# The gate's token scale as a GpSimd multiply, the weight scale inside ScalarE's silu

**Profile.** How to read it: one execution, slowest core, us unless ns; L and a number is a source line. 1 busy time by engine, 2 the same in 40 slices (tenths; PEclk the granted TensorE clock), 3 DMA queues, 4 the chain that set the end, 5 groups by cost and what they waited for, 6 DMA issues and landing times.

```text
span 3045.8 us, 38015 instructions; the slowest of 8 cores (3022.7 to 3045.8 us)
## 1 busy us (share of the span) xinstructions
PE 2688.7 (88%) x12049; PEld 1197.8 (39%) x12080; DVE 1917.0 (63%) x2015; ACT 1638.9 (54%) x1964; POOL 511.9 (17%) x364
## 2 busy tenths in 40 slices
PE   3545521899999999999999999999999999999998
PEld 1112210344444444444444444444444444444443
DVE  3688986778777787768777777776452332432421
ACT  2677874666767766678888888886010100100000
POOL 1222100323222223223222222220000000000000
PEclk8777755899999999999999999999999999999999
DMA  9999999788788877788899898987962342342430
GB/s 317 328 318 317 329 328 341 214 222 213 216 214 229 215 214 226 208 215 232 236 231 240 227 243 230 234 229 222 277 201 86 112 138 83 120 129 83 129 99 28
DMA packets 264965, 645.38 MB, mean 212 GB/s; under 512 B 17920, under 2 KB 165424, under 8 KB 239680
## 3 DMA queue, kind: packets, MB, share of 16 engines
q1 hardware_dynamic: 173232, 523.29, 59.8%
q10 hardware_dynamic: 88608, 101.21, 11.9%
q0 software_dynamic: 2928, 18.44, 1.6%
HBM read 540.63 MB, written 102.24 MB: 211 GB/s over the span
## 4 chain that ended last, share of the span: by engine, by line
PE 63%; DVE 11%; DMA 10%; issue 8%; ACT 6%; SPq 1%; ACTq 1%; DVEq 0%; POOL 0%; POOLq 0%
PE pvg L668 35%; PE pvg L732 25%; DMA ring<-wgvt 5%; DVE wop L1021 3%; ACT ring L1411 2%; PE pvg L761 2%; DMA ring<-xq 1%; DVE sg L1042 1%; DVE ub L1054 1%; DMA ringb<-wgvt 1%; ACT sn L1430 1%; DVE stk L841 1%; SPq L513 1%; ACT ring L1266 1%; DVE Mx L1069 1%
## 5 line engine op out<-in xcount | busy, mean ns | idle before, releaser
L668 PE MATMUL pvg<-q,wop 128*128 128x512 f16 x4096 | 948.7, 380 | 7.6 <-ACT sn L1430 4.1
L1587 POOL TENSOR_SCALAR ring<-ring,wsc 128x1024 f32<-128x1024 f32 x254 | 419.1, 1654 | 1251.1 <-DMA ring<-wgvt 1104.0
L668 PEld LDWEIGHTS pvg<-q,wop 128*128 128x128 fp8e4 x4096 | 400.4, 98 | 494.3 <-issue 16.4
L1430 ACT COPY sn<-pvg 128x512 f32<-128x512 f32 x512 | 294.5, 582 | 281.0 <-PE pvg L668 247.1
L732 PE MATMUL pvg<-qob,Tb 128*128 128x512 fp8e4 x1920 | 417.2, 379 | 1.7 <-DMA qob<-qo_sp 1.7
L1504 ACT ACTIVATE pvg<-Ta 128x2048 f32<-128x2048 f32 x15 | 28.2, 1882 | 696.8 <-DVE Ta L1194 696.8
L668 PE MATMUL pvg<-Ta,wop 128*128 128x512 f16 x1536 | 362.8, 379 | 10.8 <-ACT sn L1430 10.0
L668 PE MATMUL pvg<-Tb,wop 128*128 128x512 f16 x1536 | 364.1, 380 | 1.4 <-ACT sn L1430 1.4
L732 PEld LDWEIGHTS pvg<-qob,Tb 128*128 128x128 bf16 x1920 | 188.0, 98 | 228.8 <-issue 3.4
L1042 DVE TENSOR_TENSOR sg<-pvg,sn 128x1024 f32<-128x1024 f32 x128 | 156.7, 1224 | 175.2 <-PE pvg L668 118.0
L1194 DVE SCALAR_TENSOR_TENSOR Ta<-pvg,c2c,Ta 128x2048 f32<-128x2048 f32 x15 | 35.2, 2350 | 347.4 <-PE pvg L732 347.4
(11 more groups left out here) (189 smaller groups left out, 2891.4 us busy)
## 6 DMA issues: line engine op xcount, KB each, us to landing
ring<-woutT SPq DMA_DIRECT2D x256, 512.0 KB, 5.8
ring<-wgvt SPq DMA_DIRECT2D x252, 512.0 KB, 7.5
ringb<-wgvt SPq DMA_DIRECT2D x67, 1024.0 KB, 10.4
u_sp<-ub ACTq DMA_DIRECT2D x128, 512.0 KB, 6.4
ring<-u_sp SPq DMA_DIRECT2D x128, 512.0 KB, 7.6
ring<-wgvt SPq DMA_DIRECT2D x61, 1024.0 KB, 10.4
res<-xn ACTq DMA_DIRECT2D x16, 1024.0 KB, 13.2
qo_sp<-qo_t ACTq DMA_DIRECT2D x128, 128.0 KB, 7.6
```

The costliest lines, as they stand in the source:

```text
L668: r = e.matmul(o, w[:, k * 128:(k + 1) * 128], m[:, k * TS:(k + 1) * TS], start=(first and k == 0), stop=(k == 7), skip_group_check=not first)
L1430: e.copy(out=snap_of(i), in_=bank(1 - n % 2, b)).then_inc(s_sn, 1)
L1587: e.tensor_scalar(out=a, in0=a, scalar1=wsc[:, 1:2], scalar2=MAGIC, op0=ALU.mult, op1=ALU.add).then_inc(s_ts, 1)
```

**Timings so far.**

| what | value |
|---|---|
| time, median of 3 runs | 3047.08 us (3043.47 to 3047.51) |
| profiled execution, own time | 3047.34 us |
| span of its slowest core (core 4) | 3045.8 us |
| spans of the 8 cores | 3022.7 to 3045.8 us |
| TensorE matmul busy | 2688.7 us (88%) |
| VectorE busy | 1917.0 us (63%) |
| ScalarE busy | 1638.9 us (54%) |
| GpSimd busy | 511.9 us (17%) |

**Reference program.**

```python
h  = x * rsqrt(mean(x * x) + EPS) * w_norm
gv = act_quant(h) @ weight_quant(w_gv).T      # 2 x 8192 outputs
value, gate = split(gv, 2)
u = value * silu(gate)
out = act_quant(u) @ weight_quant(w_out).T
x = layernorm(x + (x + out))
```

**Modification.** VectorE's multiply by both scales after the gate's add is taken out. GpSimd multiplies the sum by the token scales instead (`row_scale`), and the weights' scale becomes the `scale` operand of ScalarE's silu. In GpSimd's program, the `row_scale` of half `v=1` of a gate set stands ahead of the four weight-scaling steps of the value set that follows.

```diff
 # VectorE, combine(), gate sets
                 e.tensor_add(out=sgv, in0=p, in1=snv).then_inc(s_done, 1)
-                e.wait_ge(s_done, n + 1)
-                cc = c1b[:, q * TS:(q + 1) * TS].rearrange("p (b w) -> p b w", b=1).broadcast_to(
-                    (128, 2, TS))
-                o3 = sgv.rearrange("p (b w) -> p b w", b=2)
-                e.scalar_tensor_tensor(out=o3, in0=o3, scalar=wsc[:, 2:3], in1=cc, op0=ALU.mult,
-                                       op1=ALU.mult).then_inc(s_g, 1)
 # ScalarE, through(), gate sets
                 e.wait_ge(s_g, n_gate(n, v))
-                e.activation(out=two(sg, v), in_=two(sg, v), func=AF.Silu).then_inc(s_silu, 1)
+                e.activation(out=two(sg, v), in_=two(sg, v), func=AF.Silu,
+                             scale=wsc[:, 2:3]).then_inc(s_silu, 1)
 # GpSimd
+        def row_scale(n, v):
+
+            q = quarter(n, v)
+            cc = c1b[:, q * TS:(q + 1) * TS].rearrange("p (b w) -> p b w", b=1).broadcast_to(
+                (128, 2, TS))
+            o3 = two(sg, v).rearrange("p (b w) -> p b w", b=2)
+            e.wait_ge(s_x if v == 0 else s_yc, n + 1)
+            e.tensor_tensor(out=o3, in0=o3, in1=cc, op=ALU.mult).then_inc(s_g, 1)
...
-        for jp in range(1, HC // 2):
-            for h in (GATE, VAL):
-                for i in range(4):
-                    scale_half(jp, h, i)
+        row_scale(0, 0)
+        for n in range(1, NSET):
+            jp, s = divmod(n, 4)
+            h = GATE if s == 1 else VAL
+            more = s in (1, 3) and jp + 1 < HC // 2
+            if n % 2:
+                row_scale(n - 1, 1)
+                if more:
+                    for i in range(4):
+                        scale_half(jp + 1, h, i)
+            else:
+                row_scale(n, 0)
```

**Outcome.** New time over old: 1.0398, so slower.

The changed kernel takes 1.0398 times as long as the kernel before, 95% interval 1.038 to 1.0415: about 3168 us, 121 us more (0.0398 x 3047). The plain median of its four runs, 3276.7 us, holds two runs in which one die had a lower TensorE clock than the other; the ratio leaves such runs out, and the two others took 3167.3 and 3169.9 us.

A forecast was written before the change was run, and what follows sets the result against it. The prediction took TensorE to bound the kernel through the product with w_gv. It added 38 us of late P5 starts to 3047 us for 3085 us, range 3040 to 3150.

The forecast's parts named there:

- The first half will absorb most of it: First half of the product with w_gv: ScalarE, busy 517.5 of 740 us, is less behind and absorbs most delay.
- 32 times 1.2 us in the second half: Second half: sign 3 us later, slack 1.9 us, so P5 1.2 us late in 32 value sets, about 38 us.
- VectorE's work is off the path, so its relief wins nothing: Product with w_gv: TensorE bounds, so removing 177.9 us of VectorE work wins at most about 19 us, TensorE's second-half idle.

**Why the prediction was wrong in size.**

The forecast was slower, 3085 us; it is slower, about 3168 us. It priced 32 value sets of the second half at 1.2 us each, 38 us, and the first half at next to nothing; they cost 86 and 38 us. The main cause is the one that was forecast. In GpSimd's program the new multiply of half v=1 stands ahead of the first weight scaling, so ScalarE's sign of the scaled weights waits for both. Behind the sign in ScalarE's program wait silu and u2, a copy of a partial sum out of PSUM, and with the copy TensorE's block product P5, which needs it. With only this first scaling put ahead of the multiply, and all else of the change kept, the kernel took 1.0045 times the time before in place of 1.0398: the place of one step is 108 of the 121 us. VectorE and GpSimd slowed each other there as much as in the changed kernel (the multiply took 2.70 us on the mean in both), so this contention without the order costs 14 us at most. Within the 108 us, though, the steps that the sign waits for are as long as the contention makes them; order and contention are not parted there. The ScalarE part of the change alone costs nothing (0.9996).

**"The first half will absorb most of it": wrong, 38 us of the 121.** The step looked at ScalarE's mean load, 517 of 740 us. But what can absorb is the slack of one copy, and it is set by the row of block products. Here are two like value sets of the first half, without `wop` sums (VectorE's sums of ternary blocks, which fall into every second value set). Of the kernel before, from the timeline (start us, us, engine, line, operation, [idle before]):

```profile
999.05 1.23 DVE L1042 TENSOR_TENSOR sg<-pvg,sn 128x1024 f32<-128x1024 f32 x1
...
1000.85 1.15 ACT L1384 ACTIVATE wop<-ring,magn 128x1024 fp8e4<-128x1024 f32 x1
...
1003.39 0.59 ACT L1430 COPY sn<-pvg 128x512 f32<-128x512 f32 x1 [0.43 <-PE pvg L668]
...
1006.54 1.89 PE L668 MATMUL pvg<-Ta,wop 128*128 128x512 f16 x8
```

and of the kernel after:

```profile
1018.24 2.66 POOL L1597 TENSOR_TENSOR sg<-sg,c1b 128x1024 f32<-128x1024 f32 x1 [12.31 <-DVE sg L1042]
1018.79 2.66 DVE L1063 TENSOR_TENSOR Mx<-sg,Mx 128x512 f32<-128x512 f32 x1
...
1021.55 1.22 DVE L1042 TENSOR_TENSOR sg<-pvg,sn 128x1024 f32<-128x1024 f32 x1
...
1022.92 2.35 POOL L1597 TENSOR_TENSOR sg<-sg,c1b 128x1024 f32<-128x1024 f32 x1 [2.02 <-DVE sg L1042]
...
1026.51 1.15 ACT L1378 ACTIVATE wop<-ring,magn 128x1024 fp8e4<-128x1024 f32 x1 [3.06 <-POOL ring L1582]
...
1028.61 0.56 ACT L1424 COPY sn<-pvg 128x512 f32<-128x512 f32 x1
...
1029.42 0.81 PE L668 MATMUL pvg<-Ta,wop 128*128 128x512 f16 x3 [1.42 <-ACT sn L1424]
```

Before, the copy u2 ended 2.6 us ahead of P5, and had itself waited 0.4 us for TensorE: 3.0 us of slack. After, the sign starts 4.96 us after the start of the add in place of 1.80, so 3.2 us later; and the add starts 6.45 us before P5 was due (1029.42 less 1.42) in place of 7.49, so 1.0 us later, because VectorE's maximum ahead of it took 2.66 us beside GpSimd's multiply of the other half. Together 4.2 us against 3.0 us of slack: the copy ends 1.2 us after P5 was due, and P5 starts 1.4 us late. By this count the order takes the slack, and most of what goes beyond it comes from the contention; no run tried this split. Without the order next to nothing is lost: with the first scaling ahead of the multiply, and the maximum as long (1.67 us on the mean here), TensorE was busy 737.6 of 740 us in this half, 738.2 before. In the sets with `wop` sums of this half P5 of the changed kernel waited 0.7 us.

**"32 times 1.2 us in the second half": mis-sized, 2.7 us a set, 86 us in all.** Two terms. First, the delay of the sign was put at 3 us, from 1.7 to 2.4 us for the multiply and 1.65 us for a scaling, against 1.9 us of slack. In every second value set VectorE forms the sums of ternary blocks at that moment, and there multiply and scaling took 3.2 and 2.1 us. The sign started 5.55 us after the add's end in place of 0.56, 5.0 us later; less the slack of 1.9 us that is 3.1 us, and P5 waited 3.1 us. In the others the two steps took about 2.35 and 1.1 us, and P5 waited 1.4 us, near the 1.2 us that were forecast for all. (The 1.65 us was a mean over scalings of 1.1 to 3.2 us.) That the two engines slow each other had been named, but given no price. Over all, the multiply took 2.70 us on the mean, 2.34 at its shortest. The GPSIMD Engine Reference of the Trainium skill (section "Elementwise — side-by-side cycle accounting") gives 4497 ns for a two-input add of 2048 32-bit elements; half of it, an estimate of 2.25 us, lies within 4% of the shortest here, and leaves the contention out.

Second, TensorE's clock was not thought of at all. After a wait of 3.1 us the granted clock fell to 0.50 for some 3 us, and in the mean of the second half it was 0.97. TensorE between 1400 and 2080 us (length, busy us and matmuls; then the weight loads, VectorE, ScalarE, GpSimd, and the granted clock), before and after:

```profile
1400.00:2080.00 680.00, 668.64 (x3083) 299.66 (x3082) 511.14 (x441) 588.27 (x660) 178.86 (x108) 1.00 0.90 234
1400.00:2080.00 680.00, 620.04 (x2765) 273.03 (x2764) 462.58 (x345) 532.09 (x593) 281.08 (x149) 0.97 0.73 211
```

That is 224 ns for a matmul in place of 217, which makes 20 us of that stretch; the idle time, 60.0 against 11.4 us, makes 49 us. So some three tenths of the loss in this stretch is the slower clock. It goes with the waits: with the one step moved no wait for a copy in the second half was over 1.4 us, and the clock stayed at 1.00.

**"VectorE's work is off the path, so its relief wins nothing": right, for more than the reason given.** VectorE lost 177.9 us of multiplies, and its busy time stayed at 1916 us: the second of two maxima went from 777 to 1644 ns, one of the `wop` sums from 1.41 to 2.26 us on the mean, which together make 165 us. The SBUF — State Buffer page of the Trainium skill (section "SBUF: two separate sides") states that a VectorE operation with two SBUF inputs and a GpSimd operation that reads SBUF shut each other out for a whole instruction. The rows above agree: the maximum that began 0.55 us after the multiply ended 0.55 us after the multiply's end, and a maximum takes 0.69 us without the multiply.

**What stays open.** How much of the loss would be left if the two engines did not slow each other, with the order kept, was not tried. A GpSimd multiply that nobody reads, put behind the scalings beside a VectorE that keeps its own multiply, cost 3.75%, and the waits point to another way: in the first half ScalarE's copies waited 101.7 us for VectorE's adds, 0.7 us in the changed kernel. So the load on GpSimd is no small matter by itself. That the change escapes this way because it takes VectorE's multiply out is likely, but not shown.

**What to carry to other kernels.**

An idle engine is not a free one: what is moved to it must be placed in its program so that no step with a near deadline stands behind a wait for a late result. Price the delay against the slack of the single operation that the bounding engine waits for, not against the mean idle time of the engine in between. And count the operations that two engines do at the same time at their stretched length, since an engine that is relieved can get its time back in contention.

**What was not expected of the hardware.**

- TensorE's granted clock went to 0.50 after single waits of 3.1 us in the midst of full work, and matmuls of 379 ns took up to 634; waits of 1.4 us in the sets between, and of 0.7 to 1.4 us in nearly every value set of the first half, left it at 1.00.
- A GpSimd multiply of 128 x 1024 floats took 2.34 to 3.20 us, by what VectorE did beside it; VectorE's `wop` sum of 1.22 us took 3.37 us beside it.
- A silu with a scale read from a tile took 0.09 us longer than one without (1.15 against 1.06 us).
